# A DLRM tower on one core: the second dense split two slots later, a y row in another buffer, ScalarE's slot work between its copies, one root per step

## The chip, the core and the metric

The kernel runs on one core of one Trainium2 chip. The metric is the device time of one execution in microseconds (us). The core has TensorE (PE in the profile; PEld is its weight loads), VectorE (DVE), ScalarE (ACT), GpSimd (POOL) and SyncE (SP, whose DMA queue is SPq). Each engine works through its own instructions in program order, and semaphores tie the engines together.

## What is computed

2048 samples. 26 rows of 64 numbers are gathered per sample from embedding tables, projected to 128 and normalised (y), mixed to 32 rows by Wsi and normalised again; a dense vector of 256 is projected and normalised (x). The pairwise products of the 33 vectors go through a linear layer with a norm, and with the dense vector through a three-layer net. Cut to what matters:

```
x = layer_norm(dense_t @ Wd.T, gd, bd)
y = layer_norm(jnp.einsum('bnd,ed->bne', sparse_t, Ws), gs, bs)
y = layer_norm(jnp.einsum('bne,pn->bep', y, Wsi), gsi, bsi)
T = jnp.concatenate([x[:, None, :], jnp.swapaxes(y, 1, 2)], axis=1)
Z = jnp.einsum('bnd,bmd->bnm', T, T)
z = layer_norm(Z[:, TRIL_I, TRIL_J] @ Wl.T, gl, bl)        # 384 of its 512 columns
h = jnp.maximum(jnp.concatenate([z, r_dense_t], 1) @ W_top1 + b_top1, 0.0)
y = jnp.maximum(h @ W_top2 + b_top2, 0.0) @ W_top3
```

## The kernel before

The batch is cut into four blocks of 512 samples (`SUPERS`) and each block into 16 steps of 32 samples, so there are 64 steps, and the loops run on past them until everything is drained. Iteration k of the main loop, here called step k, works on three groups of samples at once: `now` = k, `last` = k-1 and `older` = k-2. Every engine has its own loop over the same steps, so the order on each engine is written out by hand.

In one step PE does, in this order: `turn_rows(now)` (transposes of gathered rows, L446), `mix_features(last)` (L469, into `ps_u`), the work of slot 2k, `times_gram(now)` (L454), `gram_y(older,0)` (eight products, four per call, L490), `project(last,0)` (L480, L481), the work of slot 2k+1, `project(last,1)`, `gram_y(older,1)`. ACT does `copy_turned(now)` (L664), the root of the second half of var_y of the step before (L686), `u_high(last,0)` and `u_high(last,1)` (two copies each, L675 and L676), slot 2k, `copy_gram(older,0)` (L694, L697), `root_s(now)` (L670), slot 2k+1, `square_y` twice (L682), the root of the first half of var_y, `copy_gram(older,1)`. DVE does `u_low(last,0)` (L913), slot 2k, `variance_s(now)` (L921, L925), `u_low(last,1)`, `scale_s(now)` (L932, L934), `variance_y` twice (L940), slot 2k+1, `x_column` (L958), and `norm_y` twice (a reciprocal L945 and a product L947 each). `mix_features` of the next step waits for `scale_s`; `project(last,g)` waits for `u_high` and `u_low` of the same g; `gram_y(older,g)` waits for `norm_y`. POOL issues the gathers, 26 for four steps, at most eight steps ahead.

The work that comes once per block is cut into pieces and put into half steps, the slots, by the table `SLOTS` (L110 to L149). Slot i of block b lies in step 16(b+1) + i/2: an even slot in its first half, an odd one in its second. So slots 22 and 23 of blocks 0, 1 and 2 lie in steps 27, 43 and 59, slots 24 and 25 one step later. The stages are: the Gram rows are turned into `feat` (`turn_gram`, ten of them, slots 6 to 8), `feat` is turned (`turn_feat`, slots 9 to 11), the linear layer (slots 11 to 19), the projection of the dense part for block b+2 (`put_x`, slots 19 to 22), the turned z (`turn_z`, slots 23 and 24), `layer1` (24 to 31), `layer2` (32 to 34) and `layer3` (35). The table gives the same slot to each engine's share of a stage. For block 3 the slots lie behind the last step, so there its stages simply follow each other; this stretch is called the tail.

The dense input of a block is needed twice: for x, and again for `layer1`. The buffer `dense` holds one block's part; SP loads it (`load_dense`, L340), `dense_split` or `dense_again` on ACT copies it to `d_hi` and on DVE puts the rest into `d_lo`. SP issues the loads between the moves of Gram rows to `gram_all` (`move_gram(k)`, five DMAs each, which wait for ACT's `copy_gram(k,1)`, that is, for the end of step k+2). `layer3` writes the block's 512 outputs into a row of `feat`, `store` sends it out, and ACT's first `turn_gram` of the next block, which writes `feat`, waits for that store.

Of the kernel before, what the change touches and what calls it, by code (L numbers as in the profile page):

```python
# [131 lines left out]
for _b in range(SUPERS):  # L132
# [9 lines left out]
    SLOTS[_at + 22].append(("dense_again", _b))  # L142
    SLOTS[_at + 23] += [("turn_z", _b, 0), ("turn_z", _b, 1)]
    SLOTS[_at + 24].append(("turn_z", _b, 2))
    for _i, _items in parts("layer1", 4, 15, range(24, 32)) + parts("layer2", 2, 12, range(32, 35)):
        SLOTS[_at + _i] += [(_name, _b, *_cut) for _name, *_cut in _items]
    if _b + 1 < SUPERS:
        SLOTS[_at + 31].append(("sum_x", _b + 1))
    SLOTS[_at + 35].append(("layer3", _b))  # L149
# [30 lines left out]
def build(nc, a, out):  # L180

    ctx = ExitStack()
    with ctx:
# [85 lines left out]
        yrow = feat[0:1, 0, 0:512]  # L269
# [51 lines left out]
        def _(sp):  # L321
# [20 lines left out]
            def store(b):  # L342
                sp.wait_ge(a_yo, b + 1)
                sp.dma_start(out[b:b + 1, :], yrow).then_inc(s_out, 16)
# [16 lines left out]
            for k in range(ALL):  # L361
# [10 lines left out]
                if n == 9 and s >= 1:  # L372
                    load_dense(min(2 * s + 1, 6))
# [284 lines left out]
        def _(act):  # L658
# [25 lines left out]
            def root_y(k, g):  # L684
                act.wait_ge(d_vy, 2 * k + g + 1)
                nc.scalar.activation(std_y[:, g, :], var_y[:, g, :], ACT.Sqrt, bias=eps[:, 0:1],  # L686
                                     scale=1.0 / PJ).then_inc(a_sdy, 1)
# [40 lines left out]
            def turn_gram(b, q):  # L728
                act.wait_ge(s_q, NQ * b + q + 1)
                if b and q == 0:  # L730
                    act.wait_ge(s_out, 16 * b)
# [33 lines left out]
            def layer3(b):  # L765
                act.wait_ge(s_yo, b + 1)
                nc.scalar.activation(yrow.rearrange("o (t j) -> o t j", j=4),
# [9 lines left out]
            def steps():  # L777
                for k in range(len(SLOTS) // 2):
# [3 lines left out]
                    if older is not None:  # L782
                        root_y(older, 1)
                    if last is not None:
                        u_high(last, 0)
                        u_high(last, 1)
                    run_slot(stage, slots, 2 * k)
# [5 lines left out]
                    if last is not None:  # L793
                        square_y(last, 0)
                        square_y(last, 1)
                        root_y(last, 0)
                    if older is not None:
                        copy_gram(older, 1)
                    if k < STEPS:
                        weights(k)  # L800
# [30 lines left out]
        def _(dve):  # L831
# [110 lines left out]

            def norm_y(k, g):
                dve.wait_ge(a_sdy, 2 * k + g + 1)
                V.reciprocal(rstd_y[:, g, :], std_y[:, g, :]).then_inc(d_ry, 1)  # L945
                dve.wait_ge(d_ry, 2 * k + g + 1)
# [82 lines left out]
            for k in range(len(SLOTS) // 2):  # L1029
                now, last, _ = step(k)  # L1030
# [31 lines left out]
                if last is not None:  # L1062
                    x_column(last)
                    if last % STEPS == STEPS - 1 and last + 1 < ALL:
                        x_scale(last // STEPS + 1)
                    norm_y(last, 0)
# [109 lines left out]
```

## Time and profile before

| | us |
|---|---|
| median of 3 runs (lowest, highest) | 690.48 (689.91, 691.49) |
| the profiled execution, its own time | 691.56 |
| its span in the trace | 689.8 |
| POOL's 416 gathers, mean of one | 0.973 |

The page of the profile gives the busy time of each engine over the span. Further down it has the chain of work that ended last: PE has 59% of it, ACT 15%, DVE 12%, and 11% is time in which an engine waited for nothing that the profile shows. A row of the timeline is: start in us, duration in us, engine, line of the kernel, operation, tile written and tile read, shapes, count; in brackets the idle time of the engine ahead of it and what ended it. PE's matmul rows overlap, as matmuls are pipelined.

### The profile page before, as it was taken

To read this page: it belongs to the slowest core of one execution; us is meant where nothing else is said; L and a number is where in the kernel's file an instruction comes from. 1 tells how busy PE (TensorE), PEld (TensorE's weight loads), DVE (VectorE), ACT (ScalarE), POOL (GpSimd) and SP (SyncE) were. 2 spreads that over 40 slices of the span, in tenths; PEclk is the share of its full clock that TensorE was granted. 3 is DMA by queue.
4 is the path that set the end of the run, shared out by engine and by line. 5 is a ranking of instruction groups with operands and counts; after the bars stand their busy time and mean duration, and the time that the engine had idled before them with its cause. 6 is when DMAs were issued, how large, how long until landed. Compare 5 with 4: busy or idle time off the path is not lost.

```text
span 689.8 us, 10502 instructions
## 1 busy us (share of the span) xinstructions
PE 581.6 (84%) x3465; PEld 499.1 (72%) x3465; DVE 514.0 (75%) x1042; ACT 451.7 (65%) x1077; POOL 406.0 (59%) x421
## 2 busy tenths in 40 slices
PE   3868777978889986999889977999799949996888
PEld 3656666867778875887768866887788839885665
DVE  3699999798769996777779977888588967770341
ACT  0468878787687675777777766777777756763223
POOL 6777777777777777777777777777776100000000
PEclk9999999898999998999999998999999988998999
DMA  6122113111113212111122121111122110001000
GB/s 216 25 59 54 45 46 120 46 46 45 38 47 80 49 41 71 38 45 45 36 57 76 46 77 36 45 46 46 28 56 47 28 46 12 18 20 51 1 0 0
DMA packets 37699, 33.23 MB, mean 48 GB/s; under 512 B 20593, under 2 KB 29553, under 8 KB 37391
## 3 DMA queue, kind: packets, MB, share of 16 engines
q1 hardware_dynamic: 24335, 18.92, 9.5%
q0 software_dynamic: 13312, 13.66, 9.1%
q8 instruction: 28, 0.46, 0.3%
q14 instruction: 24, 0.20, 0.1%
HBM read 22.03 MB, written 0.01 MB: 32 GB/s over the span
## 4 chain that ended last, share of the span: by engine, by line
PE 59%; ACT 15%; DVE 12%; issue 11%; SPq 1%; DMA 1%; ACTq 0%; DVEq 0%
PE ps_b L565 17%; PE ps_z L490 12%; PE ps_y L480 6%; PE ps_u L469 5%; PE ps_t L454 5%; PE ps_y L481 4%; DVE var_y L940 3%; ACT upair L675 2%; ACT ysq L682 2%; ACT ushift L676 2%; PE ps_b L548 2%; PE ps_t L446 2%; DVE tvec L947 2%; PE ps_b L558 1%; ACT embt L664 1%
## 5 line engine op out<-in xcount | busy, mean ns | idle before, releaser
L394 POOL DMA_INDIRECT emb<-in_table,ids x416 | 404.8, 973 | 129.0 <-issue 125.2
L490 PE MATMUL ps_z<-tvec 128*128 128x136 f32 x1024 | 147.2, 289 | 4.5 <-DVE tvec L947 1.7
L490 PEld LDWEIGHTS ps_z<-tvec 128*128 128x128 f32 x1024 | 139.1, 198 | 13.0 <-issue 3.5
L940 DVE TENSOR_REDUCE var_y<-ysq 128x16 f32<-128x512 f32 x128 | 84.9, 682 | 43.0 <-ACT ysq L682 41.2
L480 PE MATMUL ps_y<-upair,wg_hi 128*128 128x512 f32 x128 | 62.5, 488 | 53.0 <-issue 47.2
L694 ACT ACTIVATE gram_now<-ps_z 128x512 f32<-128x512 f32 x128 | 76.0, 593 | 43.9 <-PE ps_z L490 40.2
L913 DVE TENSOR_TENSOR upair<-ps_u,upair 64x512 fp32r<-64x512 f32 x128 | 88.2, 689 | 11.0 <-ACT ushift L676 6.4
L947 DVE TENSOR_TENSOR tvec<-ps_y,rstd_y 128x512 f32<-128x512 f32 x128 | 88.5, 691 | 4.4
L682 ACT ACTIVATE ysq<-ps_y 128x512 f32<-128x512 f32 x128 | 73.3, 593 | 27.9 <-PE ps_y L481 27.9
L469 PE MATMUL ps_u<-mix,scaled 128*128 128x192 f32 (+4 forms) x512 | 84.9, 311 | 0.0
L675 ACT ACTIVATE upair<-ps_u 64x512 fp32r<-64x512 f32 x128 | 75.7, 591 | 10.6 <-PE ps_u L469 8.0
L469 PEld LDWEIGHTS ps_u<-mix,scaled 128*128 128x128 f32 x512 | 80.5, 200 | 0.0
L480 PEld LDWEIGHTS ps_y<-upair,wg_hi 128*128 128x128 f32 x128 | 24.8, 193 | 75.7 <-issue 67.1
L676 ACT ACTIVATE ushift<-ps_u 64x512 fp32r<-64x512 f32 x128 | 74.5, 582 | 0.0
L454 PE MATMUL ps_t<-gram,embt 128*128 128x128 f32 x416 | 59.4, 282 | 7.8 <-ACT embt L664 7.8
L454 PEld LDWEIGHTS ps_t<-gram,embt 128*128 128x128 f32 x416 | 54.8, 194 | 14.6 <-ACT embt L664 10.9
L481 PE MATMUL ps_y<-ushift,wg_lo 128*128 128x512 f32 x128 | 52.1, 407 | 0.0
L921 DVE TENSOR_TENSOR prod<-ps_t,emb 128x512 f32<-128x512 f32 (+1 forms) x64 | 37.6, 588 | 16.9 <-PE ps_t L454 15.9
L670 ACT ACTIVATE std_s<-var_s,eps 128x8 f32<-128x8 f32 (+1 forms) x64 | 19.2, 301 | 39.4 <-DVE var_s L925 38.5
L686 ACT ACTIVATE std_y<-var_y,eps 128x16 f32<-128x16 f32 x128 | 39.6, 310 | 7.4 <-DVE var_y L940 6.8
L934 DVE TENSOR_TENSOR scaled<-emb,rstd_s 128x512 f32<-128x512 f32 (+1 forms) x64 | 38.0, 593 | 2.2
L925 DVE TENSOR_REDUCE var_s<-prod 128x8 f32<-128x512 f32 (+1 forms) x64 | 37.5, 586 | 2.2
(159 smaller groups left out, 913.8 us busy)
## 6 DMA issues: line engine op xcount, KB each, us to landing
gram_all<-gram_now SPq DMA_DIRECT2D x256, 32.0 KB
emb<-in_table,ids POOLq DMA_INDIRECT x416, 2.4
dense<-in_dense SPq DMA_DIRECT2D x8, 512.0 KB, 3.8
extra_all<-extra_now SPq DMA_DIRECT2D x64, 32.0 KB
feat<-in_Wl SPq DMA_DIRECT2D x1, 1280.0 KB, 8.5
feat<-in_W SPq DMA_DIRECT2D x1, 1280.0 KB, 6.9
zn<-in_W SPq DMA_DIRECT2D x1, 512.0 KB, 9.4
ids<-in_ids SPq DMA_DIRECT2D x1, 208.0 KB, 2.4
```

Of the source, the lines that this page charges most:

```text
L394: nc.gpsimd.indirect_dma_start(emb[it % 2][:, i, g, :], None, a["table"], bass.IndirectOffsetOnAxis(ap=ids[:, it, g, i:i + 1], axis=0),).t ...
L454: mm = pe.matmul(ps_t[:, i * P:(i + 1) * P], embt[:, i * P:(i + 1) * P], gram2[:], start=True, stop=True)
L469: mm = pe.matmul(ps_u[:, (x - BS * c) * PJ:(y - BS * c) * PJ], scaled[:, i, :, :].rearrange("p g d -> p (g d)"), mix[:, i, x - f:y - f, :] ...
L480: pe.matmul(ps_y[g][:, :], wg_hi[:], upair[:, g, :], start=True, stop=False)
L490: mm = pe.matmul(ps_z[:, t // 2, (t % 2) * TW:(t % 2 + 1) * TW], tv[:, 0:4 * PJ], tv, start=True, stop=True)
L565: mm = pe.matmul(dst, *operands(c, i), start=(at == 0), stop=(at == count - 1))
L675: nc.scalar.activation(upair[0:DS, g, :], ps_u[DS * g:DS * g + DS, :], ACT.Copy)
L676: nc.scalar.activation(ushift[0:DS, g, :], ps_u[DS * g:DS * g + DS, :], ACT.Copy).then_inc(a_hi, 1)
L682: nc.scalar.activation(ysq[:, g, :], ps_y[g][:, :], ACT.Square).then_inc(a_sq, 1)
L913: V.tensor_tensor(upair[DS:P, g, :], ps_u[DS * g:DS * g + DS, :], upair[0:DS, g, :].bitcast(F32), ALU.subtract).then_inc(d_lo_u, 1)
L940: V.tensor_reduce(var_y[:, g, :], ysq[:, g, :].rearrange("p (s q) -> p s q", q=PJ), AX.X, ALU.add).then_inc(d_vy, 1)
L947: V.tensor_tensor(tvec[:, k % 2, g, :, 0:4 * PJ].rearrange("p t (j q) -> p t j q", j=4), ps_y[g][:, :].rearrange("p (t j q) -> p t j q", t ...
```

## The change

Four things are changed. The second load of a block's dense part stands one `move_gram` earlier in SP's order (n == 8 in place of 9), and its split goes from slot 22 to slot 24, behind the last `turn_z`; `layer1`, `layer2` and `layer3` and the sum of x of the next block go one slot later. The y row of block 2 is written to row 0 of `xb` in place of `feat`, and ACT's first `turn_gram` of block 3 no longer waits for a store. On ACT slot 2k runs between the two `u_high`. And var_y has one root per step over both halves, behind `copy_gram(older,1)`, and DVE one reciprocal over both in place of two.

```
-    SLOTS[_at + 22].append(("dense_again", _b))
     SLOTS[_at + 23] += [("turn_z", _b, 0), ("turn_z", _b, 1)]
-    SLOTS[_at + 24].append(("turn_z", _b, 2))
-    for _i, _items in parts("layer1", 4, 15, range(24, 32)) + parts("layer2", 2, 12, range(32, 35)):
+    SLOTS[_at + 24] += [("turn_z", _b, 2), ("dense_again", _b)]
+    for _i, _items in parts("layer1", 4, 15, range(25, 33)) + parts("layer2", 2, 12, range(33, 36)):
...
-        SLOTS[_at + 31].append(("sum_x", _b + 1))
-    SLOTS[_at + 35].append(("layer3", _b))
+        SLOTS[_at + 32].append(("sum_x", _b + 1))
+    SLOTS[_at + 36].append(("layer3", _b))
...
-        yrow = feat[0:1, 0, 0:512]
+        yrow = [xb[0:1, :] if b == SUPERS - 2 else feat[0:1, 0, 0:512] for b in range(SUPERS)]
...
-                if n == 9 and s >= 1:
+                if n == 8 and s >= 1:
                     load_dense(min(2 * s + 1, 6))
...
-            def root_y(k, g):
-                act.wait_ge(d_vy, 2 * k + g + 1)
-                nc.scalar.activation(std_y[:, g, :], var_y[:, g, :], ACT.Sqrt, bias=eps[:, 0:1],
+            def root_y(k):
+                act.wait_ge(d_vy, 2 * k + 2)
+                nc.scalar.activation(std_y[:], var_y[:], ACT.Sqrt, bias=eps[:, 0:1],
...
-                if b and q == 0:
+                if 0 < b < SUPERS - 1 and q == 0:
                     act.wait_ge(s_out, 16 * b)
...
-                    if older is not None:
-                        root_y(older, 1)
                     if last is not None:
                         u_high(last, 0)
+                    run_slot(stage, slots, 2 * k)
+                    if last is not None:
                         u_high(last, 1)
-                    run_slot(stage, slots, 2 * k)
...
                         square_y(last, 0)
                         square_y(last, 1)
-                        root_y(last, 0)
                     if older is not None:
                         copy_gram(older, 1)
+                    if last is not None:
+                        root_y(last)
...
+            def invert_y(k):
+                dve.wait_ge(a_sdy, k + 1)
+                V.reciprocal(rstd_y[:], std_y[:]).then_inc(d_ry, 1)
+                dve.wait_ge(d_ry, k + 1)
```

ACT in step 27, block 0's slots 22 and 23, before. `xb` is the spread of 1/std of x, `d_hi` the split of the dense part, `z_hi` the copy of the turned z:

```order
L675 ACTIVATE upair<-ps_u 64x512
L676 ACTIVATE ushift<-ps_u 64x512
L675 ACTIVATE upair<-ps_u 64x512
L676 ACTIVATE ushift<-ps_u 64x512
L726 ACTIVATE xb<-ps_b 128x512
L711 ACTIVATE d_hi<-dense 128x1024
L694 ACTIVATE gram_now<-ps_z 128x4x4x32
L697 ACTIVATE extra_now<-ps_z 128x32
```

ACT from the end of step 27 into step 28 now (lines are one less than before):

```order
L693 ACTIVATE gram_now<-ps_z 128x4x4x32
L696 ACTIVATE extra_now<-ps_z 128x32
L685 ACTIVATE std_y<-var_y,eps 128x32
L663 ACTIVATE embt<-ps_t 128x512
L674 ACTIVATE upair<-ps_u 64x512
L675 ACTIVATE ushift<-ps_u 64x512
L753 ACTIVATE z_hi<-ps_b 128x512
L710 ACTIVATE d_hi<-dense 128x1024
L674 ACTIVATE upair<-ps_u 64x512
L675 ACTIVATE ushift<-ps_u 64x512
L693 ACTIVATE gram_now<-ps_z 128x4x4x32
```

The split no longer stands ahead of step 27's Gram copy; it stands in step 28 behind the third `z_hi`, between the two pairs of copies of u, with the one root of var_y (128x32) ahead of the step.

DVE in a step with `layer1`, block 0, before. The first row is `h1_lo` (it is kept in `f_lo`), `var_y` are the two reductions, `tvec` the normed y:

```order
L940 TENSOR_REDUCE var_y<-ysq 128x16 x2
L1021 TENSOR_TENSOR f_lo<-feat,f_hi 128x512
L958 COPY tvec<-xt 128x8x4
L945 RECIPROCAL rstd_y<-std_y 128x16
L947 TENSOR_TENSOR tvec<-ps_y,rstd_y 128x4x128
L945 RECIPROCAL rstd_y<-std_y 128x16
L947 TENSOR_TENSOR tvec<-ps_y,rstd_y 128x4x128
L913 TENSOR_TENSOR upair<-ps_u,upair 64x512
```

The same place now:

```order
L939 TENSOR_REDUCE var_y<-ysq 128x16 x2
L959 COPY tvec<-xt 128x8x4
L944 RECIPROCAL rstd_y<-std_y 128x32
L948 TENSOR_TENSOR tvec<-ps_y,rstd_y 128x4x128 x2
L912 TENSOR_TENSOR upair<-ps_u,upair 64x512
L1022 TENSOR_TENSOR f_lo<-feat,f_hi 128x512
L920 TENSOR_TENSOR prod<-ps_t,emb 128x384
```

The two reciprocals are one, and `h1_lo` has gone from the end of a step to behind the first `u_low` of the next, since the last part of each `layer1` product now falls into an even slot.

ACT in the tail, block 3, before:

```order
L746 ACTIVATE f_hi<-ps_b 128x512 x5
L750 ACTIVATE std_o<-mv,eps 128x1 x4
L711 ACTIVATE d_hi<-dense 128x1024
L754 ACTIVATE z_hi<-ps_b 128x512 x3
L758 ACTIVATE f_hi<-ps_b,b1z 128x512
```

And now:

```order
L745 ACTIVATE f_hi<-ps_b 128x512 x5
L749 ACTIVATE std_o<-mv,eps 128x1 x4
L753 ACTIVATE z_hi<-ps_b 128x512 x3
L710 ACTIVATE d_hi<-dense 128x1024
L757 ACTIVATE f_hi<-ps_b,b1z 128x512
```

The split stands behind the three copies of z in place of ahead of them.

## Rows read from the trace of the kernel before

**Rows 1.** The page, part 1: busy time of each engine, its share, instructions.

```profile
PE 581.6 (84%) x3465; PEld 499.1 (72%) x3465; DVE 514.0 (75%) x1042; ACT 451.7 (65%) x1077; POOL 406.0 (59%) x421
```

**Rows 2.** Windows: stretch, length, busy per engine, PE's granted clock, DMA share, GB/s.

```profile
170.00:180.00 10.00, 7.71 (x39) 6.55 (x39) 7.84 (x16) 6.40 (x18) 7.56 (x9) 0.83 0.21 48
260.00:270.00 10.00, 3.63 (x18) 3.24 (x18) 5.44 (x9) 4.18 (x9) 7.87 (x8) 0.72 0.27 81
```

**Rows 3.** Waits: who waited for whom, total us, times, longest.

```profile
ACT d_hi L711 <- DMA dense<-in_dense: 10.9, 3, 4.0
```

**Rows 4.** Timeline of steps 27 and 28, block 0's slots 22 to 25.

```profile
256.69 1.13 PE L518 MATMUL ps_b<-feat,ones 128*128 128x512 f32 x2
...
259.31 0.54 SPq L340 DMA_DIRECT2D dense<-in_dense  x1
...
263.26 1.06 ACT L711 ACTIVATE d_hi<-dense 128x1024 fp32r<-128x1024 f32 x1 [3.61 <-DMA dense<-in_dense]
...
264.35 1.23 DVE L967 TENSOR_TENSOR d_lo<-dense,d_hi 128x1024 fp32r<-128x1024 f32 x1 [3.97 <-ACT d_hi L711]
...
267.46 0.77 PE L480 MATMUL ps_y<-upair,wg_hi 128*128 128x512 f32 x1 [5.87 <-issue]
...
281.32 0.48 PE L565 MATMUL ps_b<-d_hi,w_hi 128*128 128x512 f32 x1
```

**Rows 5.** Timeline of PE, blocks 1 and 2: the same two places, start and end.

```profile
407.80 1.12 PE L518 MATMUL ps_b<-feat,ones 128*128 128x512 f32 x2
...
431.87 0.48 PE L565 MATMUL ps_b<-d_hi,w_hi 128*128 128x512 f32 x1
...
558.51 0.83 PE L454 MATMUL ps_t<-gram,embt 128*128 128x128 f32 x6
...
583.98 0.48 PE L565 MATMUL ps_b<-d_hi,w_hi 128*128 128x512 f32 x1
```

**Rows 6.** Timeline of ACT and PE in steps 35 and 36, the Gram rows of block 1.

```profile
335.67 0.59 ACT L675 ACTIVATE upair<-ps_u 64x512 fp32r<-64x512 f32 x1
...
336.77 0.37 ACT L737 ACTIVATE feat<-ps_b 128x48 f32<-128x48 f32 x2
337.04 0.71 PE L548 MATMUL ps_b<-ident,gram_all 128*128 128x128 f32 x4 [1.61 <-ACT feat L737]
...
348.06 0.71 PE L548 MATMUL ps_b<-ident,extra_all 128*128 128x128 f32 x4 [2.23 <-ACT feat L737]
```

**Rows 7.** Timeline of step 34, which has no slot work: the end of the step.

```profile
332.11 1.43 DVE L940 TENSOR_REDUCE var_y<-ysq 128x16 f32<-128x512 f32 x2
...
333.14 0.60 ACT L694 ACTIVATE gram_now<-ps_z 128x512 f32<-128x512 f32 x1
...
333.55 0.24 DVE L945 RECIPROCAL rstd_y<-std_y 128x16 f32<-128x16 f32 x1
```

**Rows 8.** Timeline of ACT in step 29, block 0's layer1.

```profile
287.71 0.69 ACT L758 ACTIVATE f_hi<-ps_b,b1z 128x512 fp32r<-128x512 f32 x1 [1.20 <-PE ps_b L565]
```

**Rows 9.** Timeline of the tail.

```profile
631.95 0.37 ACT L737 ACTIVATE feat<-ps_b 128x48 f32<-128x48 f32 x2 [6.53 <-DMA out_y<-feat]
...
660.36 1.04 ACT L711 ACTIVATE d_hi<-dense 128x1024 fp32r<-128x1024 f32 x1
...
664.11 0.77 PE L565 MATMUL ps_b<-d_hi,w_hi 128*128 128x512 f32 x1
664.27 0.60 ACT L754 ACTIVATE z_hi<-ps_b 128x512 fp32r<-128x512 f32 x1 [1.14 <-PE ps_b L590]
```

**Rows 10.** Timeline of ACT: starts of steps 36 and 37, and of 52 and 53.

```profile
344.55 0.60 ACT L664 ACTIVATE embt<-ps_t 128x512 f32<-128x512 f32 x1
...
354.63 0.49 ACT L664 ACTIVATE embt<-ps_t 128x384 f32<-128x384 f32 x1
...
494.98 0.60 ACT L664 ACTIVATE embt<-ps_t 128x512 f32<-128x512 f32 x1
...
506.70 0.49 ACT L664 ACTIVATE embt<-ps_t 128x384 f32<-128x384 f32 x1
```

More of the change, by code:

```diff
@@ L343, in store @@
                 sp.wait_ge(a_yo, b + 1)
-                sp.dma_start(out[b:b + 1, :], yrow).then_inc(s_out, 16)
+                sp.dma_start(out[b:b + 1, :], yrow[b]).then_inc(s_out, 16)
             def move_gram(k):
@@ L766, in layer3 @@
                 act.wait_ge(s_yo, b + 1)
-                nc.scalar.activation(yrow.rearrange("o (t j) -> o t j", j=4),
+                nc.scalar.activation(yrow[b].rearrange("o (t j) -> o t j", j=4),
                                      ps_b[0][0:1, :].rearrange("o (j t) -> o t j", j=4), ACT.Copy).then_inc(a_yo, 1)
@@ L941, in variance_y @@
                                 ALU.add).then_inc(d_vy, 1)
+            def invert_y(k):
+                dve.wait_ge(a_sdy, k + 1)
+                V.reciprocal(rstd_y[:], std_y[:]).then_inc(d_ry, 1)
+                dve.wait_ge(d_ry, k + 1)
             def norm_y(k, g):
-                dve.wait_ge(a_sdy, 2 * k + g + 1)
-                V.reciprocal(rstd_y[:, g, :], std_y[:, g, :]).then_inc(d_ry, 1)
-                dve.wait_ge(d_ry, 2 * k + g + 1)
                 V.tensor_tensor(tvec[:, k % 2, g, :, 0:4 * PJ].rearrange("p t (j q) -> p t j q", j=4),
@@ L1029, in _ @@
             for k in range(len(SLOTS) // 2):
-                now, last, _ = step(k)
+                now, last, older = step(k)
                 if last is not None:
@@ L1065, in _ @@
                         x_scale(last // STEPS + 1)
+                    invert_y(last)
                     norm_y(last, 0)
```

## The prediction

> **What bounds the kernel now.** The page's first part comes first: PE is busy for 84% of the span, and no other engine for more than 75% [rows 1]. So PE is near its limit only on the average, and the stages have to be looked at one by one. The windows show where it is not: from 260 to 270 us PE works 3.63 of 10 us, at a granted clock of 0.72 [rows 2]. The list of waits names the cause: ACT waited three times for the load of the dense part, 10.9 us in all [rows 3], once in each of blocks 0 to 2. The timeline of one of them shows the price [rows 4]. SP issued the load at 259.31, because the load stands behind the moves of the Gram rows; ACT's split, which stands ahead of the Gram copy, sat idle for 3.61 us and ran 1.06 us; DVE's half (1.23 us) stands ahead of `variance_s` and `u_low`; and PE, whose `project(last,1)` needs that `u_low`, stood for 5.87 us. Around the turned Gram rows PE stands for ACT instead, 1.61 and 2.23 us [rows 6]. In a step without slot work DVE is busy without a gap: the reciprocal starts at 333.55, where the two reductions of var_y end (332.11 plus 1.43) [rows 7]. That is the place where the one root hurts.
>
> **The stalls, three blocks.** I measure from the first matmul behind `mix_features` of step 27 to that of step 29: 281.32 less 256.69 is 24.6 us [rows 4], and in the same way 24.1 and 25.5 us in blocks 1 and 2 [rows 5]. Now the load is issued one step (some 9 us) earlier, and the split stands one step later. The load took 3.95 us from issue to ACT's start (259.31 to 263.26) [rows 4], so it has long landed; SP's own wait ahead of it is for the split of slot 19, which is done by then. From step 27 go ACT's idle 3.61, its split 1.06 and DVE's split 1.23: 5.9 us, the length of PE's stop. The clock was low behind that stop; the price of such a stretch is taken from one step that has it in one block and not in another: step 52 lasted 11.72 us (494.98 to 506.70), step 36, the same work, 10.08 (344.55 to 354.63), so 1.6 us [rows 10]. Against that step 28 gets the two splits. ACT's lies beside DVE's `z_lo`; DVE's 1.23 us lies on the path, as PE's `layer1` needs `d_lo` and `u_low` queues behind it on DVE. Net 5.9 + 1.6 - 1.2 = 6.3 us, which leaves 18.3 us for the two steps. At 18.3 in every block the gain is 6.3, 5.8 and 7.2: **19.3 us**. Bounds: if the clock falls in step 28 all the same, 1.6 less per block; if `d_lo` hides beside other waits, 1.2 more.
>
> A rule of the Trainium skill bears on the clock here. The row first: it is 0.72 in the window of the stop, but also 0.83 from 170 to 180 us [rows 2], where steps with little slot work run and no transfer is waited for. The page "TensorE: Matmul & The Clock Gate" says in "HAM oscillation — how this bites in real kernels" that waits for transfers between groups of matmuls make the next group start at the low clock; by this alone the low stretches go with the waits, and the sum stands. Its section "A second HAM failure mode: psum-queue depth-cycling" says that many short idle times between groups can bring the clock down as well; by that the new step 28 falls as step 52 did, and the time is the first rival's.
>
> **The Gram rows, three blocks.** In steps 35 and 36 PE's third transpose of an even slot waits for ACT's `feat` copy, which stands behind both `u_high`. One pair of copies takes 1.10 us (335.67 to 336.77) [rows 6]. The slot's copies now stand ahead of the second pair, so each of the two waits (1.61, 2.23) loses 1.1 us. The second pair comes later, but its reader, `u_low(last,1)`, stands on DVE behind `variance_s`, which waits for PE's transposes too and moves forward with them. I take 1.0 per step, a tenth off for the root that now stands ahead of `copy_turned`: 2 x 3 = **6.0 us**; bounds 3 (only one of the two waits) and 7.6 (block 2's low clock goes too).
>
> **The one root.** A root and a reciprocal over 32 columns are not in the trace. The reciprocal over 16 takes 0.24 us [rows 7]; over 32 it costs between 0.24 and 0.49, and I take 0.33, so DVE saves about 0.16 us per step where it is the bound and other work (the statistics of `linear`, the weights at the start) stands between var_y and the reciprocal. Where nothing stands there, the root has to wait for the Gram copy: that starts at 333.14 and holds ACT to about 333.85 with its second part, the root of 0.31 ends at 334.15, and DVE's reciprocal starts 0.65 later than at 333.55; less the reciprocal saved, a loss of 0.4 [rows 7]. I count some 12 steps that gain 0.16 and 4 (steps 17, 18, 34, 50) that lose 0.4: **0.3 us** gained, bounds -2 and +4. In PE's bound steps (linear, layers) both lie beside matmuls, and if that cover went, each would lose the same 0.4.
>
> **The shifted layers.** All matmuls stay. The relu copies now stand between the pairs of u, where ACT waits for PE; `u_high(last,1)` and `u_low(last,1)` come later, by about the wait that is saved in front of the squares (1.20 us) [rows 8]. PE has the rest of a slot to do meanwhile. I cost this at **nothing**, with bounds of 0.3 us either way in 12 steps, 3.6 us. `layer3` goes from step 33, where it was late, to step 34, which has room: nothing. The SP queue keeps its order but for the one load.
>
> **The tail.** Here the split loses its cover. Before, it ran at 660.36, ahead of the z copies and beside the last linear norm; `layer1` started at 664.11 [rows 9]. Now it follows the third z copy, which ends at 664.87: 1.04 on ACT, 1.23 on DVE and two hand-overs of 0.05 give a start at 667.2, **3.1 us later** [rows 4, 9]. At its head the first `feat` copy waited for the store until 631.95 [rows 9]; without it the copy could follow the first four transposes some 0.9 us earlier, but PE was busy with the next four for most of that: **0.4 us** gained. Together 2.7 us lost; bounds 1.5 (a shorter low stretch) and 4.5 (a longer one).
>
> **The sum.** 19.3 + 6.0 + 0.3 - 2.7 = 22.9 us. The profiled execution took 691.56 us, so it would take 668.7; the median of the runs is 1.1 below it, and the forecast is **667.5 us**.
>
> **Rivals.** (a) *The clock falls in the new long step.* Step 28 keeps PE waiting for `d_lo` and for `u_low`; three low stretches of 1.6 us [rows 10] make it 672.3. For it: the window at 170 us [rows 2]; against it: step 36 has a wait of 2.23 us [rows 6] and still took 10.08 [rows 10]. (b) *More than counted.* `d_lo` is hidden, the relu order saves 0.3 in 12 steps and block 2's low stretch in step 52 goes: 3.6 + 3.6 + 1.6, so 658.7. (c) *The load is still late*, because SP reaches it behind the same moves: 19.3 us stay, 686.8. Against it: one step is more than twice the 3.95 us of the load. (d) *Slower: one root per step.* `norm_y` of both halves now waits for the second half's reduction, the Gram copy and the root. At 0.4 us [rows 7] in each of 64 steps this is 25.6 us, which with the rest gives 693.4 (the 0.3 counted above taken out); it decides from 0.35 us per step on (22.7 us over 64 steps). For it: DVE has 75% [rows 1] and no gap in step 34. Against it: most steps have slot work or weights behind var_y, or are PE's.
>
> **How the numbers follow.** The forecast with its small bounds (661 to 671) has 0.69, (a) 0.14, (b) 0.10, (c) 0.03, (d) 0.04. The range is 660 to 677: forecast and (a), with the tail's and the layers' bounds on top. About 0.2% is what a measurement of this kernel can tell from no change. Faster by more than that: 0.95 (all but (d) and a little between); within it 0.01; slower 0.04.
>
> **What would show it.** The wait of ACT for the dense load is gone, steps 27 and 28 take about 18.3 us from matmul to matmul, step 36 takes about 9.1 us in place of 10.08, `layer1` in the tail starts some 2.4 us behind the end of the third z copy. If PE waits for `d_lo` in step 28 and the clock is low behind it, (a) holds; if the reciprocal waits for the root in the linear or layer steps, (d). I am wrong if a step with a relu between the copies of u grows by more than 0.3 us, or if the load's wait comes back elsewhere.

## The result, and the profile after

| | before | changed |
|---|---|---|
| median, us (runs) | 690.19 (4) | 657.81 (4) |
| lowest to highest, us | 687.90 to 691.49 | 656.66 to 660.35 |
| the profiled execution, us | 691.56 | 657.92 |
| its span, us | 689.8 | 656.1 |

The ratio is 0.954, with a 95% interval of 0.950 to 0.958. The change is faster, but by 32 us where 23 were forecast, and 657.8 lies below the low end of the range, 660.

The page of the changed kernel, part 1, answers to [rows 1]: PE, DVE and ACT do nearly the same work in less time.

```profile
PE 573.9 (87%) x3465; PEld 490.0 (75%) x3465; DVE 505.5 (77%) x978; ACT 438.6 (67%) x1013; POOL 403.3 (61%) x421
```

The windows answer to [rows 2]. The second and third lie over steps 27 and 28, where the stop was; the clock in them is now 1.00. The first, at 170 us, is at 1.00 too, which the experiments will show to be no work of the change.

```profile
170.00:180.00 10.00, 7.38 (x46) 6.11 (x47) 9.13 (x18) 7.28 (x19) 7.56 (x9) 1.00 0.23 53
255.00:265.00 10.00, 7.89 (x54) 6.72 (x55) 9.46 (x17) 8.26 (x19) 7.56 (x9) 1.00 0.20 47
262.00:270.00 8.00, 6.54 (x38) 5.18 (x37) 7.41 (x13) 5.10 (x13) 6.17 (x7) 1.00 0.13 31
```

The list of waits of the changed kernel no longer has ACT's wait for the dense load [rows 3]. What stands there instead is small: PE for `d_lo` four times (one of them the tail's 2.9 us), DVE for the one root, PE for the `feat` copies.

```profile
DVE rstd_y L944 <- ACT std_y L685: 10.4, 25, 0.9
...
PE ps_b L564 <- DVE d_lo L968: 6.2, 4, 2.9
...
PE ps_b L547 <- ACT feat L736: 3.6, 6, 0.8
```

The timeline of steps 27 and 28, block 0, answers to [rows 4]. The load goes out at 244.81 and has 16 us; the split runs at 261.39 without a wait; PE waits 1.11 us for `d_lo` and goes on at full clock (a matmul of 128x512 in 0.40 us). From the first matmul behind the mix of step 27 to that of step 29 it is 269.53 less 251.75, 17.8 us; it was 24.6.

```profile
244.81 0.53 SPq L339 DMA_DIRECT2D dense<-in_dense  x1
...
251.75 1.12 PE L517 MATMUL ps_b<-feat,ones 128*128 128x512 f32 x2
...
261.39 1.05 ACT L710 ACTIVATE d_hi<-dense 128x1024 fp32r<-128x1024 f32 x1
...
263.31 1.22 DVE L968 TENSOR_TENSOR d_lo<-dense,d_hi 128x1024 fp32r<-128x1024 f32 x1
...
264.58 0.50 PE L564 MATMUL ps_b<-d_hi,w_hi 128*128 128x512 f32 x1 [1.11 <-DVE d_lo L968]
264.92 0.40 PE L564 MATMUL ps_b<-d_lo,w_hi 128*128 128x512 f32 x1
...
269.53 0.48 PE L564 MATMUL ps_b<-z_lo,w_hi 128*128 128x512 f32 x1
```

The Gram rows of block 1 (steps 35 and 36) answer to [rows 6]: the slot's copies start one pair of u copies after `embt`, and PE's two waits are 0.38 and 0.82 us, where they were 1.61 and 2.23.

```profile
322.53 0.59 ACT L674 ACTIVATE upair<-ps_u 64x512 fp32r<-64x512 f32 x1 [0.15 <-PE ps_u L468]
...
323.50 0.35 ACT L736 ACTIVATE feat<-ps_b 128x48 f32<-128x48 f32 x2
...
323.76 0.71 PE L547 MATMUL ps_b<-ident,gram_all 128*128 128x128 f32 x4 [0.38 <-ACT feat L736]
...
333.36 0.71 PE L547 MATMUL ps_b<-ident,extra_all 128*128 128x128 f32 x4 [0.82 <-ACT feat L736]
```

The end of step 34 answers to [rows 7]. The reciprocal over 32 columns waits 0.44 us for the one root and takes 0.35. It starts 0.53 us behind the end of the two reductions (322.03 less 321.50), where 0.65 was priced.

```profile
320.08 1.42 DVE L939 TENSOR_REDUCE var_y<-ysq 128x16 f32<-128x512 f32 x2
...
321.11 0.60 ACT L693 ACTIVATE gram_now<-ps_z 128x512 f32<-128x512 f32 x1 [0.33 <-PE ps_z L489]
...
321.68 0.32 ACT L685 ACTIVATE std_y<-var_y,eps 128x32 f32<-128x32 f32 x1
...
322.03 0.35 DVE L944 RECIPROCAL rstd_y<-std_y 128x32 f32<-128x32 f32 x1 [0.44 <-ACT std_y L685]
```

The tail answers to [rows 9]. The store no longer holds the first `feat` copy. The split follows the third z copy, and `layer1` starts 2.26 us behind that copy's end (630.38 less 628.12).

```profile
594.78 0.22 ACT L736 ACTIVATE feat<-ps_b 128x48 f32<-128x48 f32 x1 [3.82 <-PE ps_b L547]
...
627.52 0.60 ACT L753 ACTIVATE z_hi<-ps_b 128x512 fp32r<-128x512 f32 x1 [1.27 <-PE ps_b L589]
628.01 1.05 ACT L710 ACTIVATE d_hi<-dense 128x1024 fp32r<-128x1024 f32 x1
...
630.38 0.80 PE L564 MATMUL ps_b<-d_hi,w_hi 128*128 128x512 f32 x1 [2.89 <-DVE d_lo L968]
```

**Where the 33.7 us of span come from.** A step is counted from the start of ACT's `embt` copy to the next one, so every number of this table is a difference of two such starts in the trace; the last line runs to the end of the span, which is given to a tenth.

```
                              before   changed   gained
steps 0 to 18                 160.60    159.49     1.11
Gram rows 19+20, 35+36, 51+52  64.35     54.29    10.06
steps 21-26, 37-42, 53-58     156.11    154.13     1.98
steps 27 to 34 (block 0)       77.71     70.61     7.10
steps 43 to 50 (block 1)       77.03     70.59     6.44
steps 59 to 62 (block 2)       44.77     34.69    10.08
step 63 and the tail           87.18     90.37    -3.19
```

Another 0.12 us lie ahead of step 0. With the layers one slot later, one slot of their matmuls moves out of step 28 into steps 29 to 34, some 2 us; in block 2 it moves past step 62, so about 2 us of the 10.08 come back in the last line. The line of block 2 is also the least certain. Four of the kernels below have the same instructions as the changed kernel in steps 59 to 62 (the split of block 3 alone, and the three of the first steps); they took 34.69 to 35.93 us there. In three of them, but not in the changed kernel, a stretch of low clock lies across steps 58 and 59.

### The profile page after: what moved, and what is told of

Its sections match the earlier page's. It is cut to its first block, busy times and chain, and to the rows that moved or that the text cites. A ratio compares the mean times of both kernels' runs of the same rounds, so it can differ in the third digit from the quotient of the medians.

```text
span 656.1 us, 10373 instructions
## 1 busy us (share of the span) xinstructions
PE 573.9 (87%) x3465; PEld 490.0 (75%) x3465; DVE 505.5 (77%) x978; ACT 438.6 (67%) x1013; POOL 403.3 (61%) x421
## 4 chain that ended last, share of the span: by engine, by line
PE 56%; DVE 13%; POOL 13%; issue 8%; ACT 8%; DMA 1%; SPq 0%; DVEq 0%; ACTq 0%
PE ps_b L564 19%; POOL emb L393 13%; PE ps_z L489 11%; PE ps_u L468 6%; PE ps_t L453 4%; PE ps_y L479 4%; PE ps_y L480 3%; DVE var_y L939 3%; PE ps_b L547 3%; DVE tvec L948 2%; PE ps_t L445 2%; ACT ysq L681 1%; DVE upair L912 1%; ACT ushift L675 1%; DVE z_lo L1017 1%
## 5 line engine op out<-in xcount | busy, mean ns | idle before, releaser
L489 PE MATMUL ps_z<-tvec 128*128 128x136 f32 x1024 | 144.1, 285 | 4.1 <-issue 2.1
L489 PEld LDWEIGHTS ps_z<-tvec 128*128 128x128 f32 x1024 | 135.3, 193 | 11.7 <-issue 4.7
L948 DVE TENSOR_TENSOR tvec<-ps_y,rstd_y 128x512 f32<-128x512 f32 x128 | 82.4, 686 | 2.2
L674 ACT ACTIVATE upair<-ps_u 64x512 fp32r<-64x512 f32 x128 | 75.6, 591 | 11.4 <-PE ps_u L468 6.9
L468 PEld LDWEIGHTS ps_u<-mix,scaled 128*128 128x128 f32 x512 | 79.0, 197 | 0.4 <-DVE scaled L933 0.4
L453 PE MATMUL ps_t<-gram,embt 128*128 128x128 f32 x416 | 60.8, 286 | 10.3 <-ACT embt L663 10.3
L480 PE MATMUL ps_y<-ushift,wg_lo 128*128 128x512 f32 x128 | 50.6, 395 | 0.0
L445 PE MATMUL ps_t<-ident,emb 128*128 128x128 f32 x208 | 35.2, 284 | 2.6 <-DMA emb<-in_table,ids 2.6
L669 ACT ACTIVATE std_s<-var_s,eps 128x8 f32<-128x8 f32 (+1 forms) x64 | 19.2, 301 | 26.2 <-DVE var_s L924 25.7
```

Of the source, the lines that this page charges most:

```text
L453: mm = pe.matmul(ps_t[:, i * P:(i + 1) * P], embt[:, i * P:(i + 1) * P], gram2[:], start=True, stop=True)
L468: mm = pe.matmul(ps_u[:, (x - BS * c) * PJ:(y - BS * c) * PJ], scaled[:, i, :, :].rearrange("p g d -> p (g d)"), mix[:, i, x - f:y - f, :] ...
L489: mm = pe.matmul(ps_z[:, t // 2, (t % 2) * TW:(t % 2 + 1) * TW], tv[:, 0:4 * PJ], tv, start=True, stop=True)
L948: V.tensor_tensor(tvec[:, k % 2, g, :, 0:4 * PJ].rearrange("p t (j q) -> p t j q", j=4), ps_y[g][:, :].rearrange("p (t j q) -> p t j q", t ...
```

## The experiments

Four kernels do one part of the change alone, on the kernel before; three undo one part in the changed kernel; five test a place, a floor or a better version. This table has the steps of block 1 for the first two groups, in us, counted as above; its 35+36 and 37 to 42 are at full clock in all of them. The times are medians, with the 95% interval of the ratio to the kernel before, which was timed alongside each group (medians 690.19 with the changed kernel, 689.49 with the first four, 688.30 and 689.91 with the others). These medians differ by up to 1.9 us, so differences of some 2 us between totals of different groups tell nothing.

```
                     35+36  37-42  43+44  45-50   tail  median  ratio to before
before               20.91  52.49  25.44  51.59  87.18
dense alone          20.89  52.45  20.02  53.70  91.67  678.12  0.981-0.987
slot order alone     18.40  52.46  26.65  51.61  86.25  680.04  0.983-0.989
one root alone       20.59  51.79  26.33  51.38  84.38  684.56  0.991-0.997
y row alone          20.92  52.46  25.46  51.60  84.11  686.94  0.996-1.001
changed              18.09  51.75  17.86  52.73  90.37  657.81  0.950-0.958
 with two roots      18.41  52.54  18.32  52.73  89.64  662.58  0.958-0.966
 slot order undone   20.59  51.86  18.89  53.70  90.13  674.25  0.975-0.982
 dense part undone   18.09  51.70  26.13  51.38  84.32  675.93  0.977-0.984
```

**The dense part alone.** The load at n == 8, the split in slot 24, the layers one slot later; all else as before.

```
-    SLOTS[_at + 22].append(("dense_again", _b))
-    SLOTS[_at + 24].append(("turn_z", _b, 2))
-    for _i, _items in parts("layer1", 4, 15, range(24, 32)) + parts("layer2", 2, 12, range(32, 35)):
+    SLOTS[_at + 24] += [("turn_z", _b, 2), ("dense_again", _b)]
+    for _i, _items in parts("layer1", 4, 15, range(25, 33)) + parts("layer2", 2, 12, range(33, 36)):
...
-                if n == 9 and s >= 1:
+                if n == 8 and s >= 1:
```

> The kernel before with the dense part alone changed: load one move_gram earlier, split in slot 24, layers one slot later; two roots, both copies of u ahead of the slot, y rows as before. By the terms of the prediction: three blocks give 19.3 us, the tail takes 3.1, so 16.2 us less than before, 674.0. By the terms sized anew from the two traces (steps 27 to 34, 43 to 50 and 59 to 62 together are 23.6 us shorter in the changed kernel, and its tail some 3.3 us longer): 20 us less, 670. Rival: part of those 23.6 us belongs to the order of ACT's copies (the split and the relu between the two pairs), and this kernel gives 16 us or less. Its last step 63 to the end should be 3 us longer than before in every case.

It took 678.12, 11.4 us less. The rival held, in part for a reason that the prediction had named as its own rival (a). In step 28 the timeline shows PE waiting 1.32 us for `d_lo`, hardly more than in the changed kernel, but then the matmuls take 0.63 us each.

```profile
265.59 1.23 DVE L966 TENSOR_TENSOR d_lo<-dense,d_hi 128x1024 fp32r<-128x1024 f32 x1
...
266.87 0.54 PE L564 MATMUL ps_b<-d_hi,w_hi 128*128 128x512 f32 x1 [1.32 <-DVE d_lo L966]
267.22 0.63 PE L564 MATMUL ps_b<-d_lo,w_hi 128*128 128x512 f32 x1
```

The window over that step has the granted clock at 0.83, against 1.00 in the changed kernel.

```profile
262.00:272.00 10.00, 8.17 (x42) 6.58 (x41) 8.58 (x16) 5.91 (x13) 7.94 (x7) 0.83 0.18 39
```

Steps 28, 44 and 60 last 11.27, 11.28 and 11.31 us here and 9.89 to 9.91 in the changed kernel. In block 1 that is 1.37 of the 3.13 us by which steps 43 to 50 are longer than in the changed kernel; the other 0.79 and 0.97 lie in step 43 and in steps 45 to 50, at full clock. The Trainium skill's page "TensorE: Matmul & The Clock Gate", section "A second HAM failure mode: psum-queue depth-cycling", reports of another kernel that frequent small idle times between groups of matmuls bring the clock down and up again. The trace agrees as far as it goes: PE stood for 0.43 and 1.32 us ahead of this low stretch. In the same step of the changed kernel, with waits of 0.17 and 1.11 us, the clock stayed up.

**The slot work between the u copies alone.**

```
                         u_high(last, 0)
-                        u_high(last, 1)
                     run_slot(stage, slots, 2 * k)
+                    if last is not None:
+                        u_high(last, 1)
```

> The kernel before with ACT's slot work between the two pairs of u copies, and nothing else. By the terms of the prediction: Gram rows 2 us in three blocks, 6.0 us less, 684.2. By the traces sized anew (Gram steps 10.1 us, linear steps 2.2 us): 12 us less, 678. Rival: the Gram rows' extra came from the single root, which no longer stands ahead of the next step's copies; then 6 to 8 us less.

It took 680.04, 9.5 us less, between the rival and the 12 us. The Gram steps gave 2.51 us in block 1: PE's two waits fell to 0.38 and 0.98 us, 1.23 and 1.25 less than in [rows 6].

```profile
333.78 0.71 PE L548 MATMUL ps_b<-ident,gram_all 128*128 128x128 f32 x4 [0.38 <-ACT feat L737]
...
343.53 0.71 PE L548 MATMUL ps_b<-ident,extra_all 128*128 128x128 f32 x4 [0.98 <-ACT feat L737]
```

The 2 us of the steps with `linear` are not in it (37 to 42: 52.46 against 52.49), and the steps with relu copies between the pairs (45 to 50) kept their length, as the prediction had costed them.

**One root alone.**

```
-                        root_y(last, 0)
                     if older is not None:
                         copy_gram(older, 1)
+                    if last is not None:
+                        root_y(last)
...
+                    invert_y(last)
                     norm_y(last, 0)
```

> The kernel before with one root and one reciprocal of var_y per step, and nothing else. By the terms of the prediction: 0.3 us less (bounds 2 us more and 4 less), 689.9. Rival of the prediction: 0.4 us lost in each of 64 steps, 25.6 us more, 716. Sized anew from the traces: steps 17 and 18 gained 1.8 us and steps 34 and 50 lost 0.5 each, steps 19, 20 and their like may owe up to 4 us to it: 686 to 690.

It took 684.56, 4.9 us less, and its interval stays below 1. The rival of 25.6 us more has fallen. The gain sits in more steps than the prediction had counted: in block 1 it is 0.70 us in steps 37 to 42 (0.61 of it in 39 to 41, next to the statistics of `linear`, where the prediction had 0.16 per step), 0.32 in the Gram steps, and some 0.2 in each of the steps 45 to 47. The timeline of DVE in step 39 shows why. Before, from one `stats` to the next no idle time is longer than 0.15 us: 371.77 to 380.17 is 8.40 us, and the step lasts 8.39. DVE is the bound there, not PE.

```profile
371.77 0.70 DVE L1002 BATCH_NORM_STATS2 stats<-ps_b 128x6 f32<-128x512 f32 x1
...
372.79 0.24 DVE L945 RECIPROCAL rstd_y<-std_y 128x16 f32<-128x16 f32 x1
373.07 0.69 DVE L947 TENSOR_TENSOR tvec<-ps_y,rstd_y 128x512 f32<-128x512 f32 x1
373.68 0.24 DVE L945 RECIPROCAL rstd_y<-std_y 128x16 f32<-128x16 f32 x1
...
374.68 0.68 DVE L913 TENSOR_TENSOR upair<-ps_u,upair 64x512 fp32r<-64x512 f32 x1
...
380.17 0.70 DVE L1002 BATCH_NORM_STATS2 stats<-ps_b 128x6 f32<-128x512 f32 x1
```

With one root the same stretch is 371.58 to 379.78, 8.20 us. The one reciprocal takes 0.35 and has no wait for the root in front of it; from it to the next `u_low` it is 1.70 us, where it was 1.89.

```profile
371.58 0.70 DVE L1003 BATCH_NORM_STATS2 stats<-ps_b 128x6 f32<-128x512 f32 x1
...
372.59 0.35 DVE L944 RECIPROCAL rstd_y<-std_y 128x32 f32<-128x32 f32 x1
...
374.29 0.68 DVE L912 TENSOR_TENSOR upair<-ps_u,upair 64x512 fp32r<-64x512 f32 x1
...
379.78 0.70 DVE L1003 BATCH_NORM_STATS2 stats<-ps_b 128x6 f32<-128x512 f32 x1
```

**The y row alone.**

```
-        yrow = feat[0:1, 0, 0:512]
+        yrow = [xb[0:1, :] if b == SUPERS - 2 else feat[0:1, 0, 0:512] for b in range(SUPERS)]
...
-                if b and q == 0:
+                if 0 < b < SUPERS - 1 and q == 0:
```

> The kernel before with block 2's y row in the buffer of x and no wait for the store at the tail's first feat copy, and nothing else. By the prediction: 0.4 us less, 689.8. Rival: PE's first four transposes set the pace of the tail's head, and nothing is gained; or the store held the tail for all of 2 us, 688.

It took 686.94, and the interval of the ratio, 0.996 to 1.001, holds both no change and some 3 us: inconclusive as a time. In the trace the first `feat` copy of the tail starts 28.28 us after step 63 in place of 29.33, so the store was worth about 1.05 us there. The tail is some 3 us shorter in all, and the rest isn't the store's: 0.96 us of it lie between the last `f_hi` copy of the linear layer and the first root of std_o (4.83 us, 5.79 before), where PE's granted clock was 0.76 before (643 to 650 us) and 1.00 here.

**Two roots put back into the changed kernel.**

```
+                    if older is not None:
+                        root_y(older, 1)
...
+                        root_y(last, 0)
                     if older is not None:
                         copy_gram(older, 1)
-                    if last is not None:
-                        root_y(last)
```

> The changed kernel (657.8) with two roots and two reciprocals per step put back. If the single root is worth what it gave alone (steps 21 to 26 and 37 to 42 0.2 us each, layer steps 29 to 33 some 0.15 each, Gram steps 0.15 each), about 2 us per block come back: 662 to 664. By the prediction's term: 0.3 us, 658.1. Rival: the root is worth more beside the other parts, above all in step 27, 8.7 us with the dense part alone and 7.95 in the changed kernel; then 666 or more.

It took 662.58, 4.8 us more, within the first expectation; by the ratios to the kernel before it would be 5.7. Block 1 takes 0.32, 0.79 and 0.46 us back in steps 35+36, 37 to 42 and 43+44. Step 28 stays free of the low clock (10.02 us), so the one root is not what keeps the clock up there.

**The slot work put back behind both u copies, in the changed kernel.**

```
                         u_high(last, 0)
+                        u_high(last, 1)
                     run_slot(stage, slots, 2 * k)
-                    if last is not None:
-                        u_high(last, 1)
```

> The changed kernel (657.8) with ACT's slot work put back behind both pairs of u copies. If the parts only add, the Gram steps come back (2.5 us per block, 7.5) and the other steps stay: 665. If the slot order also hides the dense split in step 28 (11.3 us with the dense part alone, 9.9 in the changed kernel), 1.4 us more per block: 669. By the prediction's term: 663.8.

It took 674.25, 16.4 us more: more than any expectation, and far more than the 9.5 that the part gives alone. In block 1 the steps 35+36 take 2.50 back, 43+44 1.03, 45 to 50 0.97. Steps 45 to 47 last 9.17, 9.15 and 9.17 us against 8.87, 8.82 and 8.84 in the changed kernel: beside the shifted layers the place of the relu copies does save 0.3 us in each, which it doesn't alone.

In blocks 0 and 2 the low clock comes back as well: steps 20 and 52 last 11.58 and 11.56 us (9.93 in block 1), steps 28 and 60 11.47 and 11.46 (10.31 in block 1). PE's wait for `d_lo` doesn't tell the blocks apart:

```profile
267.60 0.50 PE L564 MATMUL ps_b<-d_hi,w_hi 128*128 128x512 f32 x1 [1.53 <-DVE d_lo L967]
...
413.77 0.50 PE L564 MATMUL ps_b<-d_hi,w_hi 128*128 128x512 f32 x1 [1.51 <-DVE d_lo L967]
...
557.87 0.50 PE L564 MATMUL ps_b<-d_hi,w_hi 128*128 128x512 f32 x1 [1.52 <-DVE d_lo L967]
```

The windows over these three steps have the granted clock at 0.83, 1.00 and 0.83.

```profile
263.00:273.00 10.00, 8.15 (x41) 6.64 (x41) 8.54 (x14) 5.68 (x12) 7.56 (x9) 0.83 0.18 39
409.00:419.00 10.00, 7.98 (x49) 6.48 (x48) 9.03 (x18) 6.68 (x16) 7.67 (x8) 1.00 0.20 42
553.00:563.00 10.00, 8.16 (x42) 6.68 (x41) 8.66 (x16) 5.69 (x12) 0.00 (x0) 0.83 0.07 18
```

Seven kernels have the early load and the new order (the changed kernel, the one with two roots, and five further down); none of them has the low clock in step 28, 44 or 60. The two with the early load and the old order have it in five of their six. So it is the order of ACT's slot work, of the three parts, that keeps step 28 out of the low clock.

**The dense part undone in the changed kernel.**

```
+    SLOTS[_at + 22].append(("dense_again", _b))
+    SLOTS[_at + 24].append(("turn_z", _b, 2))
-    SLOTS[_at + 24] += [("turn_z", _b, 2), ("dense_again", _b)]
...
-                if n == 8 and s >= 1:
+                if n == 9 and s >= 1:
```

> The changed kernel (657.8) with the dense part's load, split, layers and sum of x put back where they were before. If the parts only add, what the dense part alone gave (11.4 us) comes back: 669. By the prediction's terms 19.3 less 3.1: 674. Rival, from the steps' own durations: with the single root and the slot order kept, steps 27 and 28 last 26 us again instead of 17.8 in three blocks (24.5 us), and only the tail is shorter, by 3.5: 679.

It took 675.93, 18.1 us more, between the prediction's 16.2 and the 21 of the rival. Steps 27 and 28 last 26.6 us again, and 26.1 and 26.2 in the other blocks; ACT waits for the load as it did, three times and even longer.

```profile
ACT d_hi L711 <- DMA dense<-in_dense: 14.6, 3, 5.0
```

Its tail is 6 us shorter than the changed kernel's, which is the other side of this part: the late split and the layers one slot later.

**The load early, but the split back in slot 22, in all blocks.**

```
-    SLOTS[_at + 24] += [("turn_z", _b, 2), ("dense_again", _b)]
+    SLOTS[_at + 24].append(("turn_z", _b, 2))
+    SLOTS[_at + 22].append(("dense_again", _b))
```

> The changed kernel (657.8) with the dense split back in slot 22 for all four blocks, but the load still one move_gram earlier, so that it has landed (issue 244.8, landing 3.9 us later, slot 22 at some 253.5 us). If the earlier load alone took the stall away: steps 27 and 28 within 1 us of the changed kernel's 17.8, and the tail 3.3 us shorter since the split lies again beside the last linear norm: 654.5. Rival: the later place of the split did it; then step 27 grows by 2 to 5 us per block, 661 to 670.

It took 654.27 (0.947 to 0.952). Steps 27 and 28 together last 17.86 us, the changed kernel's 17.84; step 27 has grown by 1.14 and step 28 shrunk by 1.12. So the load that goes out one `move_gram` earlier took the stall away, and where the split stands makes no difference as long as its data has landed. The later slot only hurts, in the tail.

**The split of block 3 alone back in slot 22.**

```
-    SLOTS[_at + 24] += [("turn_z", _b, 2), ("dense_again", _b)]
+    SLOTS[_at + 24].append(("turn_z", _b, 2))
+    SLOTS[_at + (24 if _b + 1 < SUPERS else 22)].append(("dense_again", _b))
```

> The changed kernel (657.8) with the dense split of block 3 alone back in slot 22. By the prediction's tail term (3.1 us): 654.7, layer1 in the tail starting behind the transpose of the third z without a wait for d_lo. Rival: a stretch at the low clock takes the 3 us back: 657 to 658.

It took 653.81 (0.946 to 0.952), 4.0 us under the changed kernel's median, 3.2 by the ratios to the kernel before; the two intervals overlap, but the place is plain: from the third z copy to the first relu of `layer1` it is 5.06 us, where the changed kernel has 8.12, so 3.06 us are won, against 3.1 predicted for the loss. PE's waits for `d_lo` in `layer1` are the three of the blocks.

```profile
PE ps_b L565 <- DVE d_lo L969: 3.3, 3, 1.1
```

This and the kernel ahead of it are faster than the kernel before. That they also beat the changed kernel is shown at this place of the trace; the totals, whose intervals overlap with the changed kernel's, don't show it.

**The first steps: POOL 3 us later, and a smaller W1.** The changed kernel wins 2.6 us in steps 0 to 10 and loses 3.9 in steps 11 and 12. There SP loads W1, and PE waits 2.62 us for a gather.

```profile
112.03 0.59 SPq L366 DMA_DIRECT2D feat<-in_W  x1
...
118.70 0.48 PE L445 MATMUL ps_t<-ident,emb 128*128 128x128 f32 x1 [2.62 <-DMA emb<-in_table,ids]
```

The window behind that has the clock at 0.66.

```profile
115.00:125.00 10.00, 7.38 (x37) 7.14 (x36) 6.32 (x11) 4.12 (x10) 7.56 (x9) 0.66 0.38 131
```

Three more additions on POOL ahead of the first gather:

```
+            for i in range(3):
+                nc.gpsimd.tensor_tensor(
+                    gram_all[:, 13 * i:13 * i + 13, :].bitcast(I32).rearrange("p t q -> p (t q)").rearrange(
+                        "p (t i) -> p t i", i=TILES),
+                    ids[:].rearrange("p t g i -> p (t g) i"),
+                    base[:].unsqueeze(1).to_broadcast([P, 2 * ITERS * SUPERS, TILES]), ALU.add)
```

> The changed kernel (657.8) with three additions more on POOL ahead of the first gather (1.0 us each, their result is not used), so every gather of the first steps is issued 3 us later. If step 12 waits for the pace of the gathers (PE stood 2.6 us for one there), all of it shows: 660.8, and PE's wait in step 12 near 5.6 us. Rival: the gathers run ahead and something else holds step 12; then 658 to 659.

It took 658.90 (0.953 to 0.959), 1.1 us more. The interval nearly covers the changed kernel's, so the total tells this neither from no loss nor from a loss of 3 us. PE waits more often for gathers (four times, 5.3 us in place of once, 2.6), so the pace of the gathers does show. A low stretch follows here too, a shorter one: the same window is at 0.83. Steps 11 and 12 last 20.5 us here and 22.7 in the changed kernel. But they last 20.75, 22.45 and 23.39 in three other kernels with the changed kernel's instructions there (split in slot 22, split of block 3 alone, dense part undone), so this difference tells nothing either.

```profile
PE ps_t L451 <- DMA emb<-in_table,ids: 5.3, 4, 2.7
```

A fifth of W1. The kernel leaves the rest of it out, so its output isn't the one asked for; all waits and all work stay:

```
-                    sp.dma_start(w_raw, a["W1"]).then_inc(s_w1, 16)
+                    sp.dma_start(w_raw[:, 0:1, :], a["W1"][:, 0:1, :]).then_inc(s_w1, 16)
```

> The changed kernel (657.8) with only a fifth of W1 loaded (256 KB of 1280; the rest of the buffer keeps old values, so h is not W1's product; all waits and all work stay). The last gather of step 12 took 4.1 us from issue to PE's start in the changed kernel while this load was under way, 2.4 is the middle of all gathers. If the load holds the gather: PE's wait in step 12 falls from 2.6 to 1 us or less, and the low clock behind it with it: 653 to 656. Rival: the pace of POOL alone sets step 12: 657 to 658.

It took 654.40 (0.947 to 0.953), 3.4 us less, with intervals that overlap. PE's longest wait for a gather is 1.67 us; it is 2.62, 3.25, 3.13 and 2.89 in the four profiled executions that have these first steps and the whole W1. Steps 11 and 12 last 17.7 us, where those four have 20.75 to 23.39.

```profile
117.72 0.33 PE L445 MATMUL ps_t<-ident,emb 128*128 128x128 f32 x1 [1.67 <-DMA emb<-in_table,ids]
```

The window that was at 0.66 is at full clock.

```profile
115.00:125.00 10.00, 8.33 (x68) 7.92 (x67) 7.77 (x14) 5.85 (x14) 7.56 (x9) 1.00 0.21 43
```

Both together:

> Both of the last two: three additions more on POOL and a fifth of W1. If pace and load add up, 3 us more than the kernel with a fifth of W1 alone: 656 to 659. If without the load the gathers have slack in step 12, less than 3 us more: 654 to 656.

It took 655.64 (0.948 to 0.954), 1.2 us more than with the small W1 alone, which is within the noise; steps 11 and 12 last 19.4 us, with a low stretch in step 12. So of what the first steps win, the load of W1 takes part away by holding up a gather: that much the waits and the steps show. That most of the price is the low clock behind the wait fits the windows, but isn't shown, and what a slower POOL costs can't be told from these totals.

One caution belongs to this stretch. The kernels with the dense part or the y row alone have the same instructions as the kernel before in steps 0 to 18, but these steps took 160.60, 155.11 and 158.02 us in the three profiled executions, with the low clock at different places. So what a single profile shows there, the 1.11 us of the first table and the clock at 170 us among it, is not put down to the change.

## Why the prediction was wrong

The direction was right, and most of the gain came from the places named, but the sum was 22.9 us and the profiled execution shows 33.6. The step that failed is the one root: which steps gain by it and which lose, and how much. The Gram rows were mis-sized, and the stalls came out near their term only with help from another part. By its own terms:

- **The Gram rows, predicted 6.0, measured 10.06: mis-sized, and beyond its own upper bound of 7.6.** "I take 1.0 per step" was 1.25 for the order of the slot work and 0.16 for the root, each shown alone; the "tenth off for the root" had the wrong sign. And in block 2 step 52 lost its low clock too, 1.6 us, which the prediction had only in its upper bound.
- **The one root, predicted 0.3, measured about 4.7 (0.96 of it in the Gram rows above, 1.4 in the stalls below): the step that failed.** "I count some 12 steps that gain 0.16 and 4 (steps 17, 18, 34, 50) that lose 0.4" had too few gains, too small ones, and too many losses. Two roots put back cost 1.57 us in block 1: 0.25, 0.20 and 0.31 in steps 39 to 41, where the statistics of `linear` lie and 0.16 was taken, for DVE has hardly any idle time there; 0.32 in the Gram steps, where the prediction took a tenth off; and 0.46 in steps 43+44, where it had nothing. Of the losses, steps 34 and 50 have 0.31 each with the root alone. Steps 17 and 18 have none in sum: 7.18 and 6.99 us with the root alone, 7.30 and 6.86 with the y row alone, both without low clock. The price of the reciprocal (0.35, 0.33 taken) was right. The page's 75% for DVE hid the rest; the rows of DVE in one step with `linear` would have told.
- **The stalls, predicted 19.3, measured about 21.6: near in size, and partly by luck.** 7.10 and 6.44 in blocks 0 and 1 (6.3 and 5.8 predicted), some 8 of the 10.08 in block 2 (7.2). PE waits 1.11 us for `d_lo` as priced at 1.2, and no low clock follows. The two steps last 17.8 us matmul to matmul, 18.3 were forecast, but some 2 us of layers have left them, which the forecast didn't take off. And the dense part alone gains only 4.03 and 3.31 us in steps 27 to 34 and 43 to 50: it does bring the low clock into step 28, in all three blocks, as rival (a) said. That the clock stays up in the full change is owed to the order of the slot work, which the term didn't contain.
- **The shifted layers, predicted nothing: right for the order of the copies alone, not for the shift.** The relu copies between the pairs change no step by themselves (51.59 and 51.61). The shift puts 2.11 us into steps 45 to 50 (53.70 with the dense part alone), against the slot of matmuls that left step 44; in the changed kernel 0.97 of it is won back by the order. Step 48, which has a relu between the copies of u, grew from 8.90 to 9.87 us, more than the 0.3 that the prediction had named as a sign of being wrong; with the dense part alone it is 9.86, so it is the shift. Steps 34 and 50, where `layer3` was to cost nothing, grew by 0.33 with the dense part alone.
- **The tail, predicted -2.7, measured -3.19 with some 2 us of `layer1` and `layer2` that moved into it, so better than forecast.** The late split costs 3.06 us (3.1 predicted, `layer1` 2.26 us behind the z copy, 2.4 predicted). The store was worth about 1.05, with 0.4 predicted: mis-sized.
- **Left out: the first steps.** Nothing in the prediction priced what quicker steps run into, a gather that lands late beside the load of W1. It hardly counts in this sum, but it bears on what a further gain in the first steps would bring.

Rival (b), 658.7, came nearest, and partly for its reasons: step 52's low clock went, and the relu order saves its 0.3 us in steps 29 to 31, 45 to 47, 61 and 62, though only beside the shifted layers, and in 8 steps rather than 12. `d_lo` was not hidden. The range failed because these terms came out on the same side, two of them above their upper bounds (7.6 and 4): of the 10.8 us that the sum is short, the Gram rows have 4.1, the root in steps 21 to 26 and their like 1.7, the stalls 2.3 and the tail 1.5. The other 1.2 lie in the first steps and ahead of them, where one profiled execution shows nothing.

What stays open: by what the order of the slot work keeps the clock up in step 28. Under the old order waits of 1.51 to 1.53 us at the same place went both ways, so the wait's length is not all of it. The runs show which part decides, not how. And which of the waits in the first steps starts the low clock there was not tried.

## What to carry to other kernels

Ask for each stretch which engine has no idle time in it, not for the kernel: an operation of some 0.15 us that is taken from an engine counts in every step in which that engine runs without a gap, whatever the page's mean share says. Parts of a change don't add where they share a place: here the slot order is worth 9.5 us alone and 16.4 as the last part, in part since it also keeps the clock up behind the dense split, and the dense part 11.4 alone and 18.1 as the last. And if a late transfer is the cause, move the transfer first: the split could have stayed where it was.

## What the runs showed of the hardware that was not expected

The clock behind a wait isn't told by that wait's length: in the kernel with the slot order undone, waits of 1.53, 1.51 and 1.52 us ahead of the same matmuls of three blocks went with a granted clock of 0.83, 1.00 and 0.83. Where the low stretches fall differs between executions of the same instructions: steps 0 to 18 took 155 to 161 us in three of them, with the low clock in different steps. A reciprocal on DVE grows slower than its columns: 0.24 us over 16, 0.35 over 32. And PE's longest wait for a gather was 2.62 to 3.25 us in four executions beside a load of 1280 KB on SP's queue, and 1.67 us beside one of 256 KB.
